# Intermediates of an expert choice and of the share-weighted expert product in free PSUM columns

### What is the reference?

```python
logits = jnp.einsum('btc,ce->bte', x, router_w)                  # E = 4
topk_vals, topk_idx = jax.lax.top_k(logits, 2)
topk_weights = jax.nn.softmax(topk_vals, axis=-1)
weights = jnp.sum(jax.nn.one_hot(topk_idx, E, dtype=x.dtype) * topk_weights[..., None], axis=-2)
gate = jax.nn.silu(jnp.einsum('btc,ech->beth', x, gate_w) + gate_b[None, :, None, :])   # H = 2730
up = jnp.einsum('btc,ech->beth', x, up_w) + up_b[None, :, None, :]
expert_out = jnp.einsum('beth,ehc->betc', gate * up, down_w) + down_b[None, :, None, :]
mixed = jnp.einsum('betc,bte->btc', expert_out, weights)
```

### What was edited?

PSUM bank 7 (`misc`, 128 partitions x 512 fp32 columns) has columns 128 to 511 free once the residual was transposed through it. The change puts `mixed` into columns 128 to 383, and `cge`, `cgt`, `rank`, a second copy of the logits (`lgp`) and two results that used to overwrite their inputs (`chosen`, `picked`) into columns from 384 on. One reduction is added, which makes `lgp`; `later` is a new SBUF tile in the middle of the counting. The counts of the semaphore move up by one.

```diff
--- before.py
+++ after.py
@@ -98,11 +98,9 @@
         xn2 = sb("xn2", [P, QT, P])
         xhi, xlo = sb("xhi", [P, S], F32R), sb("xlo", [P, S], F32R)
         acc = sb("acc", [P, S])
-        mixed = sb("mixed", [P, S])
         rw, rsplit = sb("rw", [P, E]), sb("rsplit", [P, 2, E], F32R)
-        lg = sb("lg", [P, QT, E])
-        cge, cgt = sb("cge", [P, QT, E, E]), sb("cgt", [P, QT, E, E])
-        rank, wexp = sb("rank", [P, QT, E]), sb("wexp", [P, QT, E])
+        lg, later = sb("lg", [P, QT, E]), sb("later", [P, QT, E, E])
+        wexp = sb("wexp", [P, QT, E])
         ltop, wsum = sb("ltop", [P, QT]), sb("wsum", [P, QT])
         share, second = sb("share", [P, QT]), sb("second", [P, QT])
         mixw, mixb = sb("mixw", [P, QT, E]), sb("mixb", [P, QT, E, P])
@@ -132,6 +130,17 @@
         o_bank, oT_bank, wo_bank = ovb, ovb, [bank[2], bank[5]]
         xn2T_bank, x1T_bank = [bank[1], bank[4]], misc
         logit_bank = misc
+        mixed = misc[:, P:P + S]
+
+        def scratch(at, *shape):
+
+            names = "tefg"[:len(shape)]
+            n = QT * E ** (len(shape) - 1)
+            return misc[:, P + S + at:P + S + at + n].rearrange(
+                f"p ({' '.join(names)}) -> p {' '.join(names)}", **dict(zip(names, shape)))
+
+        lgp, cge, cgt = scratch(0, QT, E), scratch(8, QT, E, E), scratch(40, QT, E, E)
+        rank, chosen, picked = scratch(72, QT, E), scratch(80, QT, E), scratch(88, QT)
         gate_bank, up_bank, down_bank, mix_bank = [bank[0], bank[1]], [bank[2], bank[3], bank[6]], [bank[4], bank[5]], misc
 
 
@@ -294,7 +303,7 @@
             for m in range(AHEAD, STEPS):
                 if m == AHEAD + 7:
 
-                    pool.wait_ge(s_top2, 11)
+                    pool.wait_ge(s_top2, 12)
                     pool.tensor_tensor(second[:, :], euler[:, :], share[:, :], ALU.pow).then_inc(s_rexp, 1)
                 pool.wait_ge(s_wha, m - AHEAD + 1)
                 low(m)
@@ -590,7 +599,7 @@
             low_part(0)
             low_part(1)
 
-            other = lg[:, :, :].unsqueeze(2).to_broadcast([P, QT, E, E])
+            other = lgp.unsqueeze(2).to_broadcast([P, QT, E, E])
             own = lg[:, :, :].unsqueeze(3).to_broadcast([P, QT, E, E])
             before = cst[:, C_GE:C_GE + E * E].rearrange("p (e f) -> p e f", f=E).unsqueeze(1).to_broadcast([P, QT, E, E])
             after = cst[:, C_GT:C_GT + E * E].rearrange("p (e f) -> p e f", f=E).unsqueeze(1).to_broadcast([P, QT, E, E])
@@ -608,41 +617,42 @@
                     dve.wait_ge(s_rt, 1)
                     logits = logit_bank[:, 0:QT * 2 * E].rearrange("p (t h e) -> p t e h", h=2, e=E)
                     dve.tensor_reduce(lg[:, :, :], logits, AX.X, ALU.add).then_inc(s_top2, 1)
+                    dve.tensor_reduce(lgp, logits, AX.X, ALU.add).then_inc(s_top2, 1)
                 elif m == 4:
-                    dve.wait_ge(s_top2, 1)
-                    dve.tensor_tensor(cge[:, :, :, :], other, own, ALU.is_ge).then_inc(s_top2, 1)
-                    dve.tensor_tensor(cgt[:, :, :, :], other, own, ALU.is_gt).then_inc(s_top2, 1)
-                    dve.tensor_reduce(ltop[:, :], lg[:, :, :], AX.X, ALU.max).then_inc(s_top2, 1)
+                    dve.wait_ge(s_top2, 2)
+                    dve.tensor_tensor(cge, other, own, ALU.is_ge).then_inc(s_top2, 1)
+                    dve.tensor_tensor(cgt, other, own, ALU.is_gt).then_inc(s_top2, 1)
+                    dve.tensor_reduce(ltop[:, :], lgp, AX.X, ALU.max).then_inc(s_top2, 1)
                 elif m == 5:
-                    dve.wait_ge(s_top2, 4)
-                    dve.tensor_tensor(cge[:, :, :, :], cge[:, :, :, :], before, ALU.mult).then_inc(s_top2, 1)
-                    dve.tensor_tensor(cgt[:, :, :, :], cgt[:, :, :, :], after, ALU.mult).then_inc(s_top2, 1)
-                    dve.wait_ge(s_top2, 6)
-                    dve.tensor_tensor(cge[:, :, :, :], cge[:, :, :, :], cgt[:, :, :, :], ALU.add).then_inc(s_top2, 1)
+                    dve.wait_ge(s_top2, 5)
+                    dve.tensor_tensor(later[:, :, :, :], cge, before, ALU.mult).then_inc(s_top2, 1)
+                    dve.tensor_tensor(cgt, cgt, after, ALU.mult).then_inc(s_top2, 1)
                     dve.wait_ge(s_top2, 7)
-                    dve.tensor_reduce(rank[:, :, :], cge[:, :, :, :], AX.X, ALU.add).then_inc(s_top2, 1)
+                    dve.tensor_tensor(cge, cgt, later[:, :, :, :], ALU.add).then_inc(s_top2, 1)
+                    dve.wait_ge(s_top2, 8)
+                    dve.tensor_reduce(rank, cge, AX.X, ALU.add).then_inc(s_top2, 1)
                 elif m == 6:
-                    dve.wait_ge(s_top2, 8)
-                    dve.scalar_tensor_tensor(out=lg[:, :, :], in0=rank[:, :, :], scalar=1.5, in1=lg[:, :, :],
+                    dve.wait_ge(s_top2, 9)
+                    dve.scalar_tensor_tensor(out=lg[:, :, :], in0=rank, scalar=1.5, in1=lg[:, :, :],
                                              op0=ALU.is_lt, op1=ALU.mult).then_inc(s_top2, 1)
-                    dve.wait_ge(s_top2, 9)
-                    dve.tensor_reduce(wsum[:, :], lg[:, :, :], AX.X, ALU.add).then_inc(s_top2, 1)
                     dve.wait_ge(s_top2, 10)
-
-                    dve.scalar_tensor_tensor(out=share[:, :], in0=ltop[:, :], scalar=-2.0, in1=wsum[:, :],
+                    dve.tensor_reduce(picked, lg[:, :, :], AX.X, ALU.add).then_inc(s_top2, 1)
+                    dve.wait_ge(s_top2, 11)
+
+                    dve.scalar_tensor_tensor(out=share[:, :], in0=ltop[:, :], scalar=-2.0, in1=picked,
                                              op0=ALU.mult, op1=ALU.add).then_inc(s_top2, 1)
                 elif m == 9:
                     dve.wait_ge(s_rexp, 1)
-                    dve.scalar_tensor_tensor(out=wexp[:, :, :], in0=rank[:, :, :], scalar=0.5,
+                    dve.scalar_tensor_tensor(out=wexp[:, :, :], in0=rank, scalar=0.5,
                                              in1=second[:, :].unsqueeze(2).to_broadcast([P, QT, E]),
                                              op0=ALU.is_lt, op1=ALU.max).then_inc(s_top2, 1)
                     dve.tensor_scalar(wsum[:, :], second[:, :], 1.0, None, ALU.add).then_inc(s_top2, 1)
-                    dve.wait_ge(s_top2, 13)
+                    dve.wait_ge(s_top2, 14)
                     dve.reciprocal(share[:, :], wsum[:, :]).then_inc(s_top2, 1)
-                    dve.scalar_tensor_tensor(out=rank[:, :, :], in0=rank[:, :, :], scalar=1.5, in1=wexp[:, :, :],
+                    dve.scalar_tensor_tensor(out=chosen, in0=rank, scalar=1.5, in1=wexp[:, :, :],
                                              op0=ALU.is_lt, op1=ALU.mult).then_inc(s_top2, 1)
-                    dve.wait_ge(s_top2, 15)
-                    dve.tensor_tensor(mixw[:, :, :], rank[:, :, :], share[:, :].unsqueeze(2).to_broadcast([P, QT, E]),
+                    dve.wait_ge(s_top2, 16)
+                    dve.tensor_tensor(mixw[:, :, :], chosen, share[:, :].unsqueeze(2).to_broadcast([P, QT, E]),
                                       ALU.mult).then_inc(s_top2, 1)
 
             def hidden(m):
@@ -687,13 +697,13 @@
                 dve.wait_ge(s_mixb, 16)
                 need(dve, s_add, e)
                 by_tile = lambda v: v.rearrange("p (t n) -> p t n", t=QT)
-                dve.scalar_tensor_tensor(out=by_tile(mixed[:, :]), in0=by_tile(down_bank[e % 2][:, 0:S]),
+                dve.scalar_tensor_tensor(out=by_tile(mixed), in0=by_tile(down_bank[e % 2][:, 0:S]),
                                          scalar=db_sb[:, e:e + 1], in1=mixb[:, :, e, :],
                                          op0=ALU.add, op1=ALU.mult).then_inc(s_mix, 1)
                 dve.wait_ge(s_mix, e + 1)
                 if e == 0:
                     dve.wait_ge(s_acc0, QT)
-                dve.tensor_tensor(acc[:, :], acc[:, :], mixed[:, :], ALU.add).then_inc(s_add, 1)
+                dve.tensor_tensor(acc[:, :], acc[:, :], mixed, ALU.add).then_inc(s_add, 1)
 
             for m in range(STEPS):
                 top_two(m)
@@ -887,7 +897,7 @@
                 ins.then_inc(s_rt, 1)
 
             def transpose_shares():
-                pe.wait_ge(s_top2, 16)
+                pe.wait_ge(s_top2, 17)
                 pe.transpose(mix_bank[0:QT * E, 0:P], mixw[:, :, :].rearrange("p t e -> p (t e)"), ident).then_inc(s_mixt, 1)
 
             def up_products(dst, hi, lo):
```

### What did one profiled run look like?

The page is one execution under the profiler, slowest core; times in us unless marked ns, Lnnn a source line. Parts: engine busy times, 40 slices in busy tenths (PEclk is TensorE's granted clock), DMA queues, the critical chain, the costliest instruction groups (busy, mean ns, idle before and its releaser), DMA issues.

```text
span 138.8 us, 3209 instructions; the slowest of 8 cores (136.8 to 138.8 us)
## 1 busy us (share of the span) xinstructions
PE 127.7 (92%) x1095; PEld 119.4 (86%) x1095; DVE 108.0 (78%) x284; ACT 115.3 (83%) x250; POOL 99.6 (72%) x74
## 2 busy tenths in 40 slices
PE   7399599999799999958999999999999999999990
PEld 5277488887499989958999999999999999999980
DVE  1369999995637999999566869978976877997782
ACT  4358999986389989939699999999999999999550
POOL 3436699992238988965788897899797899889200
PEclk9999999999999999996899999999999999999999
DMA  4839930433003567573479766757656767300001
GB/s 57 186 58 279 314 150 0 112 115 120 0 5 113 116 213 194 161 211 116 115 159 316 209 165 200 214 142 197 187 171 205 196 166 214 101 0 0 5 0 38
DMA packets 8800, 19.14 MB, mean 138 GB/s; under 512 B 1224, under 2 KB 3024, under 8 KB 8784
## 3 DMA queue, kind: packets, MB, share of 16 engines
q1 hardware_dynamic: 8784, 18.94, 48.6%
HBM read 18.80 MB, written 0.14 MB: 136 GB/s over the span
## 4 chain that ended last, share of the span: by engine, by line
PE 70%; DVE 13%; ACT 7%; issue 3%; DMA 3%; POOL 1%; SPq 0%; DVEq 0%; ACTq 0%
PE bank L895 12%; PE bank L896 12%; PE bank L898 12%; PE bank L922 6%; PE bank L916 6%; PE bank L915 6%; PE bank L776 5%; PE bank L792 3%; ACT gact L394 3%; DMA w<-in_wts 3%; PE bank L764 2%; DVE hlo L681 2%; DVE bank L664 2%; PE bank L714 2%; ACT whi L416 2%
## 5 line engine op out<-in xcount | busy, mean ns | idle before, releaser
L281 POOL TENSOR_TENSOR wlo<-wraw,whi 128x768 fp32r<-128x768 f32 (+1 forms) x44 | 80.9, 1840 | 17.0 <-ACT whi L416 15.8
L895 PE MATMUL bank<-xhi,whi 128*128 128x256 f32 x172 | 49.5, 288 | 2.4 <-DVE hlo L681 2.0
L664 DVE SCALAR_TENSOR_TENSOR bank<-bank,wbias,gact 128x256 f32<-128x256 f32 x84 | 37.2, 487 | 17.9 <-ACT gact L394 16.4
L896 PE MATMUL bank<-xhi,wlo 128*128 128x256 f32 x172 | 48.9, 284 | 0.0
L898 PE MATMUL bank<-xlo,whi 128*128 128x256 f32 x172 | 48.6, 283 | 0.0
L394 ACT ACTIVATE gact<-bank,wbias 128x256 f32<-128x256 f32 x88 | 37.1, 479 | 5.4 <-PE bank L898 4.4
L895 PEld LDWEIGHTS bank<-xhi,whi 128*128 128x128 f32 x172 | 33.0, 192 | 3.2 <-DVE hlo L681 2.4
L416 ACT ACTIVATE whi<-wraw 128x768 fp32r<-128x768 f32 (+1 forms) x41 | 34.7, 847 | 0.0
L898 PEld LDWEIGHTS bank<-xlo,whi 128*128 128x128 f32 x172 | 33.0, 192 | 0.0
L896 PEld LDWEIGHTS bank<-xhi,wlo 128*128 128x128 f32 x172 | 32.9, 191 | 0.0
L681 DVE TENSOR_TENSOR hlo<-bank,hhi 128x512 fp32r<-128x512 f32 x40 | 27.3, 683 | 0.2
(11 more groups left out here) (121 smaller groups left out, 142.5 us busy)
## 6 DMA issues: line engine op xcount, KB each, us to landing
wraw<-in_wpair SPq DMA_DIRECT2D x40, 384.0 KB, 4.0
wraw<-in_wlast SPq DMA_DIRECT2D x4, 320.0 KB, 3.6
mixb<-shares SPq DMA_DIRECT2D x1, 512.0 KB, 4.8
mask_sb<-in_mask SPq DMA_DIRECT2D x2, 128.0 KB, 3.8
x<-in_x SPq DMA_DIRECT2D x1, 128.0 KB, 2.3
w<-in_wts SPq DMA_DIRECT2D x1, 128.0 KB, 4.2
ctx_sb<-in_ctxT SPq DMA_DIRECT2D x1, 128.0 KB, 4.1
w<-in_wts SPq DMA_DIRECT2D x2, 64.0 KB, 5.8
```

The costliest lines, as they stand in the source:

```text
L281: pool.tensor_tensor(lo[:, 0:w], raw[:, 0:w], hi[:, 0:w].bitcast(F32), ALU.subtract).then_inc(s_w, 1)
L664: ins = dve.scalar_tensor_tensor(out=dst, in0=src, scalar=bias, in1=gate, op0=ALU.add, op1=ALU.mult)
L895: pe.matmul(dst, hi, xhi[:, :], start=True, stop=False)
L896: pe.matmul(dst, lo, xhi[:, :], start=False, stop=False)
```

### How long did it take before?

| what | value |
|---|---|
| time, slowest core | 140.26 us, median of 3 runs (140.25 to 140.54) |
| span of the profiled execution, slowest core (core 3) | 138.8 us (the other cores 136.8 to 138.5) |
| TensorE matmul busy | 127.7 us, 92% |
| ScalarE busy | 115.3 us, 83% |
| VectorE busy | 108.0 us, 78% |
| GpSimd busy | 99.6 us, 72% |
| mean granted TensorE clock, core 3 | 0.988 |
| chain that ended last | TensorE 70%, VectorE 13%, ScalarE 7% |

### What happened to the run time?

The kernel now needs 2.3% less time.

The changed kernel took 137.2 us (median of 4 runs, 136.68 to 137.70) where the kernel before took 140.31 us (140.25 to 140.54): a ratio of 0.9769, 95% interval 0.9741 to 0.9798. In a later comparison they took 136.76 and 140.35 us, a ratio of 0.9751 (0.9725 to 0.9777).

A forecast was written before the change was run, and what follows sets the result against it. The prediction took TensorE to bound the kernel once the expert products run, with VectorE costing time only where TensorE waits for it. From 140.26 us it took 3.3 and 0.4 to reach 136.6 us, range 135.7 to 138.2.

The forecast's parts named there:

- The term for the pause and the clock behind it: Expert part, 60 to 68 us: TensorE's wait for hlo and lower clock leave it 18 + 11 matmuls short, 3.3 us.
- The term for the earlier stalls: Before 57 us: shorter stalls of the same kind may give back another 0.4 us.
- The sum: Whole kernel: 140.26 - 3.3 - 0.4 = 136.6 us.
- the adds into acc give nothing: Expert loop: three adds fall to about 0.5 us each, but off the path, since TensorE is full there; no gain.
- The small term: VectorE: the extra reduction and slower PSUM writes cost at most 0.2 us, off the path.
- The rival: Expert choice: VectorE still waits with a PSUM input, pause stays, about 0.3 added: 140.6 us; chances same 0.04, slower 0.03.

### Why was the prediction right, and where its terms were off?

The main cause, as predicted: VectorE's small operations of the expert choice had both inputs in SBUF, and those that began inside a subtraction of GpSimd had to wait for its end. Five of them took 6.2 us together (1.71, 0.46, 0.56, 1.68 and 1.74 us) and take 0.8 us with one input in PSUM. Those stalls held up the hidden products behind them, TensorE paused 1.9 us near 61 us, and on six of eight cores its clock was lower behind that. Without them the expert part (from the first matmul of the gate to the last add into acc) takes 94.6 to 94.8 us on every core of the profile instead of 97.1 to 98.6. With the choice alone in PSUM, and `mixed` left in SBUF, the time fell to 0.9834 of before, and to 0.9771 in a repeat; with the new tiles and operations but all of them in SBUF it stayed at 0.9996.

That GpSimd is what they wait for was inferred from two ends that fell together (61.22 and 61.19 us). Cutting GpSimd's operations into thirds showed it: the longest stall fell from 1.74 to 0.78 us with VectorE's instructions untouched, though the time fell only to 0.9945, since more operations waited and weights came late on four cores. The Trainium skill states the same in "SBUF — State Buffer", section "Who interferes with whom": a VectorE instruction with two SBUF inputs reads the second one over an interface shared with GpSimd and blocks behind a GpSimd instruction that reads SBUF. The traces agree: the same 128x8 operation took 1.74 us with two inputs in SBUF and 0.15 us with one of them in PSUM.

The predicted 136.6 us was 0.6 us below the first measurement, 137.2, and 0.2 us below the second, 136.8.

- The term for the pause and the clock behind it, 29 matmuls or 3.3 us, held: 70 matmuls from 60 to 68 us where 41 had been. It is two things of different kinds. Core 0, which kept its clock, lost 2.4 us in the whole expert part to gaps; the six cores with a lower clock (0.61 on the slowest from 64 to 68 us) lost 1.5 us more than that.
- The term for the earlier stalls, 0.4 us, came with no working and was too small: from 48 to 56 us TensorE went from 63 to 69 matmuls, at its pace of 8.75 per microsecond 6 / 8.75 = 0.7 us. Both terms together are 4.0 us, and the expert part of the slowest core fell by 3.9.
- The sum took this gain for the gain in the time. The time is that of the slowest core, and the cores begin the expert part at different times, in a stage that the change leaves as it was: at 35.8 to 37.6 us before, at 35.8 to 38.5 after. What sets this in the attention was not looked into. In the two profiles the slowest core of after began 0.9 us later than that of before, and 3.9 became 3.0; the medians differ by 3.1 us in the first comparison and by 3.6 us in the second.
- That the adds into acc give nothing, since TensorE is full there, held for the time of the kernel before: with only `mixed` in PSUM it was 1.0015. It was not so on every core. Where ScalarE has waited 1.0 us or more for weights around 75 us, an add of 1.43 us makes TensorE wait: on one core of the kernel before it cost about 0.5 us, hidden since other cores were later still. With the choice mended such cores are among the last, and there the add costs 0.6 us or more (29 instead of 36 matmuls from 80 to 84 us). In the time of the whole kernel this isn't resolved: 0.9771 (0.9732 to 0.9810) with `mixed` in SBUF, 0.9751 (0.9725 to 0.9777) with it in PSUM.
- The small term, at most 0.2 us for the extra reduction and slower PSUM writes, off the path, held: the reduction took 0.17 us, and operations of the choice that now write to PSUM took 0.01 us more or the same.
- The prediction had only operations with two SBUF inputs wait, which was incomplete. A TENSOR_SCALAR of 128x2 elements, one input and the output in SBUF, went from 0.16 to 1.61 us and gave back 1.45 of the 5.3 us that the five operations had won. It did not bring the pause back: TensorE started 34 matmuls from 60 to 64 us.

The rival, that VectorE's small operations wait even with an input in PSUM, fell with the first trace of the changed kernel: they took 0.15 to 0.20 us each.

### What carries over to other kernels?

Where GpSimd works in long instructions, a tiny VectorE operation with two SBUF inputs can cost what is left of GpSimd's instruction (up to 1.74 us here), and with one input in free PSUM columns it cost its own 0.16 us. Do this first to the operations that the bottleneck engine waits behind: three stalls of 1.0 us elsewhere were worth nothing in the time, and in the traces they cost something only on cores where weights came late. Look at the cores apart and cut the changed stage out of each, since the start of that stage varied by 1.8 to 2.7 us between cores, where the change was worth 3.9 us of the expert part.

### What did the runs show of the hardware beyond that?

- A single-input TENSOR_SCALAR between SBUF tiles also waits for GpSimd (1.61 us, ending within 0.02 us of GpSimd's operation; 0.78 us with GpSimd in thirds), while a TENSOR_REDUCE from SBUF that began inside a GpSimd operation (at 51.92 us) took 0.17 us, and the RECIPROCAL behind the TENSOR_SCALAR took 0.17 us with GpSimd's instructions whole and in thirds. The Trainium skill lists `tensor_scalar` among the operations that can take the shared pair of ports, in "SBUF — State Buffer", section "Who interferes with whom", and TENSOR_REDUCE as one that on trn2 never does; the traces agree with both.
- An operation right behind one that has waited can get through or wait in turn. With GpSimd's instructions whole it got through: the TENSOR_SCALAR at 59.29 us took 0.15 us, behind a wait of 1.68. With them in thirds it waited too: 0.78 us at 50.69, behind 0.73 at 50.03, and 0.78 us for the TENSOR_SCALAR at 59.24, behind 0.37. What decides it is not shown. The shorter waits came with more of them, 6.9 instead of 7.9 us in all.
- The same pause of 1.9 us cost some cores the clock and others not, in one execution of one program: 0.61 against 1.00 from 64 to 68 us on cores 3 and 0 of the kernel before. What decides it is not shown.
- Why weights come late around 75 us on some cores (0.2 to 2.3 us of waiting) was not tried. It comes soon after the 512 KB spread of the shares, in the same queue as the weights (on the slowest core of the changed kernel issued at 67.2 us and landed 6.1 us later).
